# A sum over 12500 buckets on one core: chunks alternate between the halves of TensorE's array, and the multiplication by row becomes one loop over stage buffers

## The chip, the cores and the metric

The kernel runs on one core of one Trainium2 chip. The metric is device time in microseconds (us) of one execution; the median of three runs is given. TensorE multiplies, VectorE, ScalarE and GpSimd work elementwise, SyncE issues transfers, and 16 DMA engines carry them out.

## The reference

```python
# inputs: [512, 12500] float32 in 0..1, embeddings: [12500, 64] float32
out = jnp.matmul(inputs, embeddings)
s = jnp.sum(inputs, axis=-1, keepdims=True)
out = jnp.where(s > 0, out / s, jnp.zeros_like(out))
```

The result is a weighted mean of the embeddings for each of 512 rows: a product with a contraction over 12500 buckets, and the sum of the weights.

## The kernel before

The host packs both inputs into one array `packed` of 12500 buckets by 576 floats: 64 of the embedding (`DIM`), then the 512 weights (`ROWS`) of that bucket. A chunk is 128 buckets, one on each partition, 288 KB. 97 chunks and a rest of 84 buckets are read, 28.8 MB, in this order, all by SyncE's queue: the head (one chunk), a ring of three slots of six chunks that is filled four times (72 chunks), five blocks of 6, 4, 3, 2 and 1 chunks with buffers of their own (`shrinking`), eight single chunks (`tail`), and the rest in two pieces.

For head, ring and shrinking blocks, `multiply` holds the chunk's 64 embedding columns in TensorE and streams the weights: columns 0 to 63 of the array give the products of rows 0 to 255, columns 64 to 127 those of rows 256 to 511, both in the PSUM tensor `products`, embedding dimension by row. The sums of the weights of these chunks are made lane by lane (over chunks, not over partitions): VectorE adds two chunks at a time to `lane_acc` in PSUM, four of the six in a slot, and GpSimd adds the other two to `pool_acc`, one at a time. A slot is given back when TensorE, VectorE and GpSimd have each counted up `slot_used`; SyncE waits for all three and then issues the refill.

The tail works the other way round, by row. ScalarE copies `products` to `turned_in`, TensorE turns it with four transposes into `by_row` (row by dimension, with a column for the sum of weights), and `add_by_row` then adds each tail chunk: the weights of 64 rows are held, and 65 columns are streamed, a one and the 64 embedding columns, in eight calls a chunk. VectorE makes `lane_sum` from the accumulators, and TensorE adds it to the sum column between tail chunks 4 and 5. After the rest, VectorE looks at the sums of half 0 (greater than zero, reciprocal, choice), divides, and does the same for half 1; SyncE stores each half.

TensorE's whole program stands in a loop of two passes, in three parts:

```python
            with pe.Fori(0, 2) as run:
                with pe.If(run > 0):
                    ring_and_shrinking()
                with pe.If(run > 0):
                    turn_products()
```

In the first pass the conditions are false and nothing but branches is executed.

Of the kernel before, what the change touches and what calls it, by code (L numbers as in the profile page):

```python
# [13 lines left out]
WIDTH = DIM + ROWS  # L14
TILES = P // DIM
TILE_ROWS = ROWS // TILES
GROUPS = ROWS // P
TILE_GROUPS = GROUPS // TILES


CHUNKS = 6
SLOTS = 3
ROUNDS = 4
SHRINKING = [6, 4, 3, 2, 1]
FIRST_SHRUNK = [sum(SHRINKING[:i]) for i in range(len(SHRINKING))]
TAIL = 8
HEAD = P
RING_END = HEAD + ROUNDS * SLOTS * CHUNKS * P
# [3 lines left out]
assert 0 < REST <= P and GROUPS == TILES * TILE_GROUPS  # L32
# [3 lines left out]
VECTOR_CHUNKS = {6: 4, 4: 3, 3: 2, 2: 2, 1: 1}  # L36
# [9 lines left out]
RING_PAIRS = len(pairs(CHUNKS))  # L46
RING_POOL = CHUNKS - VECTOR_CHUNKS[CHUNKS]
POOL_ADDS = ROUNDS * SLOTS * RING_POOL + sum(n - VECTOR_CHUNKS[n] for n in SHRINKING)


def weighted_mean_kernel(nc, packed, out):
# [5 lines left out]
    with ExitStack() as ctx:  # L57
# [10 lines left out]
        ring = sb("ring", [P, SLOTS, CHUNKS, WIDTH])  # L68
# [3 lines left out]
        identity = sb("identity", [P, DIM])  # L72
        turned_in = sb("turned_in", [P, TILE_ROWS])
# [9 lines left out]
        by_row = psum("by_row", [P, TILES, ROWS])  # L83
        groups = by_row[:, :, 0:TILE_GROUPS * (DIM + 1)].rearrange("p t (h w) -> p t h w", w=DIM + 1)

        head_loaded = sem("head_loaded")
        slot_loaded = [sem(f"slot_loaded{s}") for s in range(SLOTS)]
        shrinking_loaded = [sem(f"shrinking_loaded{i}") for i in range(len(SHRINKING))]
        tail_loaded = [sem(f"tail_loaded{c}") for c in range(TAIL)]
        rest_loaded = [sem(f"rest_loaded{half}") for half in range(TILES)]  # L90
        slot_used = [sem(f"slot_used{s}") for s in range(SLOTS)]
# [5 lines left out]
        identity_step = sem("identity_step")  # L97
        ones_set = sem("ones_set")
        scale_cleared = sem("scale_cleared")
        products_done = sem("products_done")  # L100
        products_copied = sem("products_copied")
# [9 lines left out]
        def block_chunk(i, c):  # L111
            return shrinking[:, FIRST_SHRUNK[i] + c, :]

        @block.sync
        def _(sp):
            sp.dma_start(head[:, :], packed[0:HEAD, :]).then_inc(head_loaded, 16)  # L116
            for s in range(SLOTS):
                sp.dma_start(ring[:, s], rows_of(HEAD + s * CHUNKS * P, CHUNKS)).then_inc(slot_loaded[s], 16)  # L118
            with sp.Fori(1, ROUNDS) as r:  # L119
                for s in range(SLOTS):  # L120
                    sp.wait_ge(slot_used[s], r * READERS)
                    sp.dma_start(ring[:, s],  # L122
                                 rows_of((r * SLOTS + s) * (CHUNKS * P) + HEAD, CHUNKS)).then_inc(slot_loaded[s], 16)
# [7 lines left out]
            cut = DIM + TILE_ROWS  # L131
            sp.dma_start(rest[0:REST, 1:1 + cut], packed[TAIL_END:BUCKETS, 0:cut]).then_inc(rest_loaded[0], 16)
            sp.dma_start(rest[0:REST, 1 + cut:], packed[TAIL_END:BUCKETS, cut:]).then_inc(rest_loaded[1], 16)
            for half in range(TILES):
                sp.wait_ge(divided, 1 + half)
                own = slice(TILE_GROUPS * half, TILE_GROUPS * (half + 1))
                sp.dma_start(out[:, own, :], result[:, own, :]).then_inc(out_stored, 16)
# [3 lines left out]
        def _(pe):  # L141
            def multiply(chunk, start=False, stop=False):

                for t in range(TILES):
                    first = DIM + TILE_ROWS * t
                    mm = nc.tensor.matmul(products[DIM * t:DIM * (t + 1), 0:TILE_ROWS], chunk[:, 0:DIM],  # L146
                                          chunk[:, first:first + TILE_ROWS], start=start, stop=stop)
                return mm

            def add_by_row(half, held, streamed, width, stop=False):  # L150

                for h in range(TILE_GROUPS):
                    for t in range(TILES):
                        rows = P * (TILE_GROUPS * half + h) + DIM * t
                        mm = nc.tensor.matmul(groups[DIM * t:DIM * (t + 1), half, h, 0:width],  # L155
                                              held[:, rows:rows + DIM], streamed, start=False, stop=stop,
                                              skip_group_check=True)
# [158 lines left out]
```

## Time and profile before

| | |
|---|---|
| time, median of 3 runs | 78.92 us (78.76 to 79.34) |
| time of the profiled execution | 79.0 us |
| its span, first to last instruction | 77.2 us |
| TensorE matmul, weight load busy | 49.9 us, 30.2 us |
| VectorE, GpSimd, ScalarE busy | 41.3, 37.2, 1.7 us |
| data queue, share of 16 DMA engines | 91.5% of the span |
| read, mean rate | 28.80 MB, 375 GB/s |

The profile is of one execution; its clock starts at the first instruction, and the time is 1.8 us more than the span. Busy time says how long an engine worked, not whether anything waited for it. Matmuls overlap, so their summed durations are no measure of TensorE's pace; the distance between starts is.

### The profile page before, as it was taken

Reading aid. Unit: us, or ns where it says so; the run is one execution under the profiler, and the core shown is the slowest. Engines: PE = TensorE matmul, PEld = TensorE weight load, DVE = VectorE, ACT = ScalarE, POOL = GpSimd, SP = SyncE. Lnnn points to the kernel's source line nnn. Section 1 sums busy time; section 2 is a strip of 40 time slices with the busy share of each in tenths; the row PEclk is TensorE's granted clock in tenths of the full one; section 3 lists DMA queues with packets and bytes.
Section 4 is the critical chain, followed back from the end, with each engine's and each line's share of the span. In section 5 each row is a group of like instructions: output and inputs, shape, how many; then the busy total and the mean of one; then the engine's idle time right before and its main releaser. Section 6 shows DMA issues by size and latency. Waiting matters only on the chain.

```text
span 77.2 us, 1358 instructions
## 1 busy us (share of the span) xinstructions
PE 49.9 (65%) x520; PEld 30.2 (39%) x520; DVE 41.3 (54%) x43; ACT 1.7 (2%) x2; POOL 37.2 (48%) x39
## 2 busy tenths in 40 slices
PE   0004199967758493939394857758493999799920
PEld 0001055625344352616061624344352654398710
DVE  4030091937566483919192847556482978970060
ACT  6000000000000000000000000000000000100000
POOL 6100092846657482929293856657492976000000
PEclk9999999999999999999999999999999999999999
DMA  0999999989999999999999999999999999999002
GB/s 14 355 423 423 417 415 437 430 294 444 415 437 415 451 415 451 401 415 423 444 423 415 423 444 430 401 444 430 423 413 425 414 404 392 393 388 329 31 0 68
DMA packets 4230, 28.97 MB, mean 375 GB/s; under 512 B 476, under 2 KB 900, under 8 KB 2436
## 3 DMA queue, kind: packets, MB, share of 16 engines
q1 hardware_dynamic: 4228, 28.93, 91.5%
q8 instruction: 2, 0.03, 0.2%
HBM read 28.80 MB, written 0.13 MB: 375 GB/s over the span
## 4 chain that ended last, share of the span: by engine, by line
DMA 61%; SPq 18%; PE 13%; issue 2%; DVE 2%; DVEq 0%
DMA ring<-packed_dram 45%; DMA tail<-packed_dram 17%; SPq L130 13%; PE products L146 11%; SPq L126 3%; PE by_row L155 2%; SPq L118 1%; SPq L122 1%; DVE result L257 1%; SPq L116 1%; DVE scale L255 0%; DVE positive L250 0%; DVE inverse L252 0%; SPq L119 0%; DVEq L254 0%
## 5 line engine op out<-in xcount | busy, mean ns | idle before, releaser
L146 PE MATMUL products<-ring 128*64 128x256 f32 x288 | 35.3, 398 | 14.7 <-DMA ring<-packed_dram 14.7
L273 POOL TENSOR_TENSOR pool_acc<-ring,pool_acc 128x512 f32<-128x512 f32 x24 | 30.6, 1276 | 24.9 <-DMA ring<-packed_dram 24.0
L218 DVE TENSOR_TENSOR lane_acc<-ring,lane_acc 128x1024 f32<-128x1024 f32 x24 | 29.5, 1229 | 23.4 <-DMA ring<-packed_dram 23.0
L146 PEld LDWEIGHTS products<-ring 128*64 128x64 f32 x288 | 20.5, 143 | 29.9 <-DMA ring<-packed_dram 20.1
L218 DVE TENSOR_TENSOR lane_acc<-shrinking,lane_acc 128x1024 f32<-128x1024 f32 (+1 forms) x7 | 7.5, 1077 | 2.5 <-DMA shrinking<-packed_dram 2.2
L146 PE MATMUL products<-shrinking 128*64 128x256 f32 x64 | 7.7, 385 | 1.5 <-DMA shrinking<-packed_dram 1.5
L273 POOL TENSOR_TENSOR pool_acc<-shrinking,pool_acc 128x512 f32<-128x512 f32 x4 | 5.1, 1281 | 2.6 <-DMA shrinking<-packed_dram 2.6
L146 PEld LDWEIGHTS products<-shrinking 128*64 128x64 f32 x64 | 4.2, 136 | 4.9 <-DMA shrinking<-packed_dram 3.2
L146 PE MATMUL products<-head 128*64 128x256 f32 x4 | 1.1, 658 | 6.8 <-issue 6.8
L155 PE MATMUL by_row<-tail 128*64 128x65 f32 x128 | 4.8, 226 | 0.2
L155 PEld LDWEIGHTS by_row<-tail 128*64 128x64 f32 x128 | 4.2, 137 | 0.7 <-DMA tail<-packed_dram 0.6
L146 PEld LDWEIGHTS products<-head 128*64 128x64 f32 x4 | 0.3, 207 | 6.8 <-issue 6.8
L250 DVE TENSOR_SCALAR positive<-by_row 128x2 uint32<-128x2 f32 x2 | 0.3, 155 | 4.6 <-PE by_row L155 4.6
L218 DVE TENSOR_TENSOR lane_acc<-head,lane_acc 128x512 f32<-128x512 f32 x1 | 0.7, 697 | 2.1 <-DMA head<-packed_dram 2.1
L268 ACT COPY turned_in<-products 128x256 f32<-128x256 f32 x1 | 0.4, 372 | 65.1 <-PE products L146 65.1
L222 DVE MEMSET lane_acc<- 128x1024 f32 x1 | 0.9, 912 | 1.0 <-PEq L309 1.0
L268 ACT ACT_TABLE_LOAD x1 | 1.3, 1283 | 0.7 <-PEq L309 0.7
L181 PE MATMUL by_row<-identity,turned_in 64*128 64x64 f32 x4 | 0.3, 240 | 0.6 <-ACT turned_in L268 0.6
L243 DVE TENSOR_TENSOR lane_sum<-lane_sum,lane_acc 128x512 f32<-128x512 f32 x1 | 0.7, 686 | 0.0
L240 DVE TENSOR_TENSOR lane_sum<-pool_acc,lane_acc 128x512 f32<-128x512 f32 x1 | 0.7, 686 | 0.0
L276 POOL MEMSET pool_acc<- 128x512 f32 x1 | 0.5, 526 | 0.3 <-POOLq L309 0.3
L155 PE MATMUL by_row<-rest 84*64 84x65 f32 x16 | 0.6, 222 | 0.0
(16 smaller groups left out, 4.5 us busy)
## 6 DMA issues: line engine op xcount, KB each, us to landing
ring<-packed_dram SPq DMA_DIRECT2D x12, 1728.0 KB, 9.4
tail<-packed_dram SPq DMA_DIRECT2D x8, 288.0 KB, 17.8
shrinking<-packed_dram SPq DMA_DIRECT2D x1, 1728.0 KB, 13.0
shrinking<-packed_dram SPq DMA_DIRECT2D x1, 1152.0 KB, 15.4
shrinking<-packed_dram SPq DMA_DIRECT2D x1, 864.0 KB, 17.0
shrinking<-packed_dram SPq DMA_DIRECT2D x1, 576.0 KB, 18.0
head<-packed_dram SPq DMA_DIRECT2D x1, 288.0 KB, 3.2
shrinking<-packed_dram SPq DMA_DIRECT2D x1, 288.0 KB, 18.2
```

Source lines behind the costliest of these rows:

```text
L116: sp.dma_start(head[:, :], packed[0:HEAD, :]).then_inc(head_loaded, 16)
L118: sp.dma_start(ring[:, s], rows_of(HEAD + s * CHUNKS * P, CHUNKS)).then_inc(slot_loaded[s], 16)
L122: sp.dma_start(ring[:, s], rows_of((r * SLOTS + s) * (CHUNKS * P) + HEAD, CHUNKS)).then_inc(slot_loaded[s], 16)
L126: sp.dma_start(shrinking[:, first:first + n, :], rows_of(RING_END + first * P, n)).then_inc(shrinking_loaded[i], 16)
L130: sp.dma_start(tail[:, c, 1:], packed[at:at + P, :]).then_inc(tail_loaded[c], 16)
L146: mm = nc.tensor.matmul(products[DIM * t:DIM * (t + 1), 0:TILE_ROWS], chunk[:, 0:DIM], chunk[:, first:first + TILE_ROWS], start=start, sto ...
L155: mm = nc.tensor.matmul(groups[DIM * t:DIM * (t + 1), half, h, 0:width], held[:, rows:rows + DIM], streamed, start=False, stop=stop, skip_ ...
L218: nc.vector.tensor_tensor(lane_acc[:, 0:lanes, :], chunks, lane_acc[:, 0:lanes, :], ALU.add).then_inc(vector_added, 1)
L222: nc.vector.memset(lane_acc[:, :, :], 0.0).then_inc(sums_cleared, 1)
L257: nc.vector.tensor_tensor(result[:, own, :], groups[:, half, :, 1:], scale[:, own].unsqueeze(2).broadcast_to([P, TILE_GROUPS, DIM]), ALU.m ...
L268: nc.scalar.copy(turned_in[:, :], products[:, 0:TILE_ROWS]).then_inc(products_copied, 1)
L273: nc.gpsimd.tensor_tensor(pool_acc[:, :], chunk, pool_acc[:, :], ALU.add).then_inc(pool_added, 1)
```

## The change

- `multiply` makes one call a chunk: 64 columns of the array take all 512 rows, chunk c in half c % 2. The two halves of `products` then hold partial sums of the same rows. VectorE clears `products` and `by_row` at the start in place of start flags.
- The ring has 16 chunks in slots of 6, 5 and 5, filled five times (80 chunks); then come two blocks of three chunks, and ten tail chunks in place of eight.
- TensorE's two passes and its conditions go. The multiplication by row is one loop of four rounds over three stage buffers (`stage`), for twelve pieces: the ten tail chunks, the products ("turned", with a stacked identity streamed, which adds the two halves in the same step), and the lane sums ("lane", streamed against a one and 64 zeros). Ahead of TensorE, ScalarE copies chunks 0, 1, 2, 4, 6, 8 and the products into the buffers, VectorE chunks 3, 5, 7, 9 and the lane sums. `staged` and `stage_used` count for each buffer. The rest is read where it lands, as before.
- VectorE looks at the sums of half 1 before it divides half 0. ScalarE issues the store of half 1.

```diff
+SLOTS = [6, 5, 5]
+ROUNDS = 5
+SHRINKING = [3, 3]
+TAIL = 10
-VECTOR_CHUNKS = {6: 4, 4: 3, 3: 2, 2: 2, 1: 1}
+VECTOR_CHUNKS = {6: 4, 5: 3, 3: 2}
+BUFFERS = 3
+TURNED, LANE = "turned", "lane"
+STAGED = [0, TURNED, 1, 2, LANE, 3, 4, 5, 6, 7, 8, 9]
+STAGE_ROUNDS = len(STAGED) // BUFFERS
+BY_VECTOR = [3, 5, 7, 9]
+BY_SCALAR = [0, 1, 2, 4, 6, 8]
+FULL = 2
...
+            def multiply(chunk, tile):
+
+                return nc.tensor.matmul(products[DIM * tile:DIM * (tile + 1), :], chunk[:, 0:DIM], chunk[:, DIM:],
+                                        start=False, stop=False, skip_group_check=True)
...
+            pe.wait_ge(products_cleared, 1)
+            pe.wait_ge(head_loaded, 16)
+            multiply(head, 1)
+            with pe.Fori(0, ROUNDS) as r:
+                for s, n in enumerate(SLOTS):
+                    pe.wait_ge(slot_loaded[s], (r + 1) * 16)
+                    for c in range(SLOT_AT[s], SLOT_AT[s] + n):
+                        mm = multiply(ring[:, c, :], c % TILES)
+                    mm.then_inc(slot_used[s], 1)
+            for i, n in enumerate(SHRINKING):
+                pe.wait_ge(shrinking_loaded[i], 16)
+                for c in range(FIRST_SHRUNK[i], FIRST_SHRUNK[i] + n):
+                    mm = multiply(shrinking[:, c, :], c % TILES)
+            mm.then_inc(products_done, 1)
+
+            pe.wait_ge(by_row_cleared, 1)
+            pe.wait_ge(identity_step, 1 + TILES)
+            with pe.Fori(0, STAGE_ROUNDS) as r:
+                for b in range(BUFFERS):
+                    pe.wait_ge(staged[b], (r + 1) * FULL)
+                    for half in range(2):
+                        mm = add_by_row(half, stage[:, b, SUMMED:], stage[:, b, 0:SUMMED])
+                    mm.then_inc(stage_used[b], 1)
+            pe.wait_ge(ones_set, 2)
+            for half in range(2):
+                pe.wait_ge(rest_loaded[half], 16)
+                add_by_row(half, rest[0:REST, SUMMED:], rest[0:REST, 0:SUMMED]).then_inc(half_done, 1)
...
+            nc.vector.memset(products[:, :], 0.0).then_inc(products_cleared, 1)
             nc.vector.memset(lane_acc[:, :, :], 0.0).then_inc(sums_cleared, 1)
+            nc.vector.memset(by_row[:, :, 0:HALF_GROUPS * SUMMED], 0.0).then_inc(by_row_cleared, 1)
...
+            at = STAGED.index(LANE)
+            dve.wait_ge(stage_used[at % BUFFERS], at // BUFFERS)
+            dve.wait_ge(only_sums_set, 2)
+            nc.vector.tensor_copy(stage[:, at % BUFFERS, 0:SUMMED], only_sums[:, :]).then_inc(staged[at % BUFFERS], 1)
             dve.wait_ge(lanes_summed, 1)
+            nc.vector.tensor_tensor(stage[:, at % BUFFERS, SUMMED:], lane_sum[:, :], lane_acc[:, 1, :],
+                                    ALU.add).then_inc(staged[at % BUFFERS], FULL - 1)
+            for c in BY_VECTOR:
+                at = STAGED.index(c)
+                dve.wait_ge(stage_used[at % BUFFERS], at // BUFFERS)
+                dve.wait_ge(tail_loaded[c], 16)
+                nc.vector.tensor_copy(stage[:, at % BUFFERS, :], tail[:, c, :]).then_inc(staged[at % BUFFERS], FULL)
...
+            look_at_sums(0)
+            choose_scale(0)
+            look_at_sums(1)
+            divide(0)
+            choose_scale(1)
+            divide(1)
...
+            def stage_chunk(c):
+                at = STAGED.index(c)
+                if at >= BUFFERS:
+                    act.wait_ge(stage_used[at % BUFFERS], at // BUFFERS)
+                act.wait_ge(tail_loaded[c], 16)
+                nc.scalar.copy(stage[:, at % BUFFERS, :], tail[:, c, :]).then_inc(staged[at % BUFFERS], FULL)
+
+            act.wait_ge(ones_set, 2)
+            stage_chunk(BY_SCALAR[0])
             act.wait_ge(products_done, 1)
+            nc.scalar.copy(stage[:, TURNED_BUFFER, SUMMED:], products[:, :]).then_inc(staged[TURNED_BUFFER], FULL)
+            for c in BY_SCALAR[1:]:
+                stage_chunk(c)
+            act.wait_ge(divided, 2)
+            act.dma_start(out[:, own(1), :], result[:, own(1), :]).then_inc(out_stored, 16)
```

## Rows read from the trace of the kernel before

**Rows 1.** The page's chain of work that ended last, shares by engine.

```profile
DMA 61%; SPq 18%; PE 13%; issue 2%; DVE 2%; DVEq 0%
```

**Rows 2.** Windows: from:to, length, TensorE busy (matmuls), granted clock, DMA share, GB/s.

```profile
14.00:15.00 1.00, 1.00 (x12) 1.00 1.04 442
15.00:16.00 1.00, 1.00 (x12) 1.00 1.20 304
16.00:17.00 1.00, 0.69 (x8) 1.00 0.76 304
...
24.00:34.00 10.00, 6.45 (x56) 1.00 1.01 427
...
67.00:69.00 2.00, 1.44 (x40) 1.00 1.06 392
...
70.00:71.00 1.00, 0.93 (x34) 1.00 1.05 358
71.00:72.00 1.00, 0.88 (x29) 1.00 0.41 102
72.00:73.00 1.00, 0.97 (x30) 1.00 0.07 24
```

**Rows 3.** Timeline, start of the span: start, length, engine, line, tiles, count [idle before].

```profile
4.04 0.70 DVE L218 TENSOR_TENSOR lane_acc<-head,lane_acc 128x512 f32<-128x512 f32 x1 [2.09 <-DMA head<-packed_dram]
...
6.79 1.12 PE L146 MATMUL products<-head 128*64 128x256 f32 x4 [6.79 <-issue]
9.47 2.49 DVE L218 TENSOR_TENSOR lane_acc<-ring,lane_acc 128x1024 f32<-128x1024 f32 x2 [4.73 <-DMA ring<-packed_dram]
...
9.97 0.23 PEld L146 LDWEIGHTS products<-ring 128*64 128x64 f32 x2 [0.19 <-issue]
...
14.31 11.06 SPq L122 DMA_DIRECT2D ring<-packed_dram  x4
...
17.90 2.36 PEld L146 LDWEIGHTS products<-ring 128*64 128x64 f32 x24 [1.67 <-DMA ring<-packed_dram]
```

**Rows 4.** Instruction queue in windows 3.3:4.4 and 9:10.5: transfers, MB, share of 16 engines.

```profile
q8 instruction: 1, 0.02, 5.2%
...
q8 instruction: 1, 0.02, 4.0%
```

**Rows 5.** Timeline, end of the span, columns as in group 3.

```profile
67.96 1.96 PEld L155 LDWEIGHTS by_row<-tail 128*64 128x64 f32 x64
...
71.87 0.55 PEld L155 LDWEIGHTS by_row<-tail 128*64 128x64 f32 x16 [0.26 <-DMA tail<-packed_dram]
72.58 0.55 PEld L155 LDWEIGHTS by_row<-tail 128*64 128x64 f32 x16 [0.16 <-DMA tail<-packed_dram]
73.04 0.55 PEld L155 LDWEIGHTS by_row<-rest 84*64 84x64 f32 x16
...
73.62 0.16 DVE L250 TENSOR_SCALAR positive<-by_row 128x2 uint32<-128x2 f32 x1 [4.56 <-PE by_row L155]
...
74.89 0.29 DVE L257 TENSOR_TENSOR result<-by_row,scale 128x128 f32<-128x128 f32 x1
```

**Rows 6.** Groups by line: shapes, count, busy us, mean ns, idle before it.

```profile
L146 PE MATMUL products<-ring 128*64 128x256 f32 x288 | 35.3, 398 | 14.7 <-DMA ring<-packed_dram 14.7
L273 POOL TENSOR_TENSOR pool_acc<-ring,pool_acc 128x512 f32<-128x512 f32 x24 | 30.6, 1276 | 24.9 <-DMA ring<-packed_dram 24.0
L218 DVE TENSOR_TENSOR lane_acc<-ring,lane_acc 128x1024 f32<-128x1024 f32 x24 | 29.5, 1229 | 23.4 <-DMA ring<-packed_dram 23.0
...
L222 DVE MEMSET lane_acc<- 128x1024 f32 x1 | 0.9, 912 | 1.0 <-PEq L309 1.0
...
L240 DVE TENSOR_TENSOR lane_sum<-pool_acc,lane_acc 128x512 f32<-128x512 f32 x1 | 0.7, 686 | 0.0
...
L268 ACT COPY turned_in<-products 128x256 f32<-128x256 f32 x1 | 0.4, 372 | 65.1 <-PE products L146 65.1
```

More of the change, by code:

```diff
@@ L100, in weighted_mean_kernel @@
         products_done = sem("products_done")
-        products_copied = sem("products_copied")
+        staged = [sem(f"staged{b}") for b in range(BUFFERS)]
+        stage_used = [sem(f"stage_used{b}") for b in range(BUFFERS)]
         half_done = sem("half_done")
@@ L109, in weighted_mean_kernel, with own @@
         block = ctx.enter_context(nc.Block())
-        def block_chunk(i, c):
-            return shrinking[:, FIRST_SHRUNK[i] + c, :]
+        def own(half):
+            return slice(HALF_GROUPS * half, HALF_GROUPS * (half + 1))
         @block.sync
@@ L141, in _ @@
         def _(pe):
[L142 to L147, printed above, removed]
-                return mm
[L150 to L157, printed above, removed]
-                return mm
@@ new lines, in add_by_row @@
+            def add_by_row(half, held, streamed):
+                for h in range(HALF_GROUPS):
+                    for t in range(TILES):
+                        rows = P * (HALF_GROUPS * half + h) + DIM * t
+                        mm = nc.tensor.matmul(groups[DIM * t:DIM * (t + 1), half, h, :], held[:, rows:rows + DIM],
+                                              streamed, start=False, stop=False, skip_group_check=True)
+                return mm
+            pe.wait_ge(products_cleared, 1)
@@ L226, in _ @@
             with dve.Fori(0, ROUNDS) as r:
-                for s in range(SLOTS):
+                done = 1
+                for s, n in enumerate(SLOTS):
                     dve.wait_ge(slot_loaded[s], (r + 1) * 16)
-                    for i, (a, b) in enumerate(pairs(CHUNKS)):
-                        add(ring[:, s, a:b, DIM:], b - a, (r * SLOTS + s) * RING_PAIRS + (i + 2))
+                    for a, b in pairs(n):
+                        done += 1
+                        add(ring[:, SLOT_AT[s] + a:SLOT_AT[s] + b, DIM:], b - a, r * sum(ROUND_PAIRS) + done)
                     dve.sem_inc(slot_used[s], 1)
-            adds = 1 + ROUNDS * SLOTS * RING_PAIRS
+            adds = 1 + ROUNDS * sum(ROUND_PAIRS)
             for i, n in enumerate(SHRINKING):
```

162 lines of the change are left out of this document (58 added, 104 removed).

## The prediction

> **What bounds the kernel now.** I read the chain that ended last first [rows 1]. The DMA queue and the transfers are 79% of it, TensorE 13%. Then the windows [rows 2]: from 24 to 34 us the 16 DMA engines are busy all the time and bring 427 GB/s, while TensorE is busy 6.45 of 10 us. So the transfer of 28.8 MB is the bound, and a change of the arithmetic counts only where it moves a transfer or lies behind the last one. Three places matter.
>
> First, the early dip. The ring holds 18 chunks, so 19 with the head are asked for at once. The first refill is issued at 14.31, after TensorE has finished slot 0 (acted on at 9.47) [rows 3]. From 15 to 17 us only 304 GB/s arrive in place of 442: 2 x 138 KB, or 0.62 us of transfer, are lost [rows 2]. TensorE is slow there: at 9.97 to 10.40 two weight loads take 0.43 us, which is 0.85 us for the four of a chunk, against 24 in 2.36 us (0.4 a chunk) at 17.90; the granted clock reads 1.00, the 2.4 GHz level, in all windows shown, so the pace and not the clock row tells it. It had nearly no work before.
>
> Second, the end. The queue brings 392 GB/s until 69 us, 358 in 70 to 71, but then 102 and 24 GB/s for two whole microseconds [rows 2]. Most DMA engines are done soon after 71; a few laggards bring the last bytes some 1.3 us later (1.2 to 1.5), and a transfer counts as landed only when its last engine is done. What makes an engine late: two transfers of the instruction queue [rows 4]. Their shares are 5.2% of 16 engines in a window of 1.1 us (0.92 us) and 4.0% in one of 1.5 us (0.96 us), so each holds one engine for nearly 1 us. The first lies in the time in which TensorE ran its program once without work: VectorE took the head at 4.04, TensorE only at 6.79, and what it waited for is no transfer of data [rows 3].
>
> Third, behind the last transfer: tail chunk 7 is taken at 72.58, the rest at 73.04, the first look at sums begins at 73.62, the last division ends at 75.18 (74.89 + 0.29) [rows 5], and the stores fill the span to 77.2. The profiled execution took 79.0, 1.8 more than its span and 0.08 over the median of 78.92; I add to 79.0.
>
> **The instruction program.** The dry pass goes, and the straight program shrinks from 154 matmul calls (2 head, 36 ring, 32 shrinking, 4 turning, 64 tail, 8 sums, 8 rest) to 55 (1, 16, 6, 24, 8). A call is two loads and two matmuls: 72 ring chunks, two calls each, give 288 of either [rows 6]. So some 610 instructions become 220. I take it that neither fetch is needed then. TensorE can take the head at about 4 us; the gain there is nothing, since slot 0 lands later. But slot 0 is itself held up by the engine that made the first fetch: it should be complete 0.9 us sooner, at about 8.6. The Trainium skill ("Runtime: NRT & Kernel Launch", Instruction fetch mechanics) says that a taken branch to a target outside the two 16 KiB pages at hand forces a fetch by DMA; the two fetches of 0.02 MB agree. The same section gives TensorE 128 KiB, by which neither kernel would fetch; the trace speaks against that.
>
> **The ring is 16 chunks, in slots of 6, 5, 5.** It runs dry two chunks sooner: 2 x 0.69 us (0.295 MB at 427 GB/s) = 1.38. The refill comes 0.9 sooner, so the dip grows by 0.5 for the engines that were on time (0 to 1.4 as bounds). Later rounds are safe: a slot of 5 is used up within 2.6 us of landing (two GpSimd adds of 1.28 [rows 6]), and the other two slots cover over 6.8 us.
>
> **TensorE on chunks.** Before, a chunk is 2 halves x 256 rows; now one half x 512, and the next chunk takes the other half. The stream per half and the alternation of halves stay, so I take 0.43 to 0.47 us a chunk as now, with up to 0.4 more at the end of a slot with an odd count. That lies beside the transfers: slot 0's 6 chunks in 2.9 to 3.2 of its 11 us round. VectorE's new clears (512 and 260 elements) stand before 4 us; at the rate of the clear of 1024 in 0.91 [rows 6] they add 0.7 to a start at 1.04, so they are done by 2.7.
>
> **Smaller pieces.** Transfers of one chunk go at 392, not 427 GB/s [rows 2]: 0.75 us, not 0.69. There is one more of them (11 for 10), and three more chunks go in blocks of 3 (0 us to the 0.06 each); slots of 5 are unseen. I add 0.15 (0 to 0.3).
>
> **The last data.** Engines on time end 1.3 before 72.58, plus 0.5, plus 0.15: tail chunk 9 is taken at 71.9, 0.65 sooner than chunk 7 now. Bounds: 71.3 and, if the laggards stay, 73.0.
>
> **Staging.** Each tail chunk is copied (577 elements) before TensorE reads it. For the last one, by VectorE, that lies wholly on the path. No such copy is in the trace; the nearest rows are the add of 512 in 0.69 (with 65 more elements at 1.04 ns, the slope from 686 to 1229, 0.75) and the clear at 0.89 ns an element, 0.51 [rows 6]. I take 0.6, between them, plus 0.05 for one more semaphore. The Trainium skill ("VectorE: DVE Perf Modes", The perf-mode tier table) has fp32 copies within SBUF at 2x, 2048 elements in 1227 ns; my estimate from it is 0.46 for 577, and the sum below would be 0.14 lower.
>
> Does TensorE keep up with the 12 staged pieces? The second block of 3 lands 10 tail chunks (7.5 us) before the last, at 64.4; three chunks and their latency end by 66.3. ScalarE's copy of 512 products (0.37 for 256 [rows 6]; 0.6 to 0.74) makes "turned" ready at 66.9. A piece takes TensorE 0.49 (64 loads in 1.96 [rows 5]); a buffer comes round after a copy of 0.65, 0.7 of matmuls (0.55 of loads [rows 5] and the end of the last matmul) and two semaphores, 1.45 for three pieces, 0.48 each. Behind "turned" stand nine pieces ahead of chunk 9: 66.9 + 10 x 0.49 = 71.8. Chunk 9 is staged at 72.5, so there is 0.7 us of slack. VectorE's wait for "turned" to leave its buffer (67.6) stands ahead of two writes (0.2 + 0.69) for "lane" and then chunks 3, 5, 7 and 9; that gives "lane" at 68.5, about its turn. The two pieces more than before and the full "turned" and "lane" (16 matmuls each) are in the twelve.
>
> **Division.** VectorE now looks at half 1 before it divides half 0, which fills the waits of 0.1 to 0.2 us for its own semaphores: 0.07 off the end. The second store goes out from ScalarE; the first had been issued 0.7 us ahead of it anyway, so nothing.
>
> **Sum.** -1.3 (laggards) + 0.5 (dip) + 0.15 (pieces) + 0.65 (last copy) - 0.07 = -0.07: 78.9.
>
> **Rivals.** (a) The gain stays: the dip is no deeper than now and the copy takes 0.51: -1.3 + 0.15 + 0.56 - 0.07 = -0.66, 78.3; with no cost of pieces and laggards of 1.5, 78.0. For it: the on-time engines may be fed before they are dry. Against: two chunks less in a ring that already ran dry.
> (b) Slower: the fetches stay, so the program does not do what it says. Slot 0 is then taken at 9.47, the refill stays at 14.3, and the ring dries 1.38 sooner. Engines on time end at 71.3 + 1.4 + 0.15 = 72.85, laggards near 73.0: +0.45 + 0.65 - 0.07 = +1.0, 80.0. It decides if a fetch of 0.9 us holds an engine before slot 0 is complete. Against: 220 instructions are fewer than the first part of the old program, which ran without such a wait after 6.79.
> (c) The staging cannot keep up: from 0.56 us a piece on, TensorE's queue is what ends last. At 0.64 a piece (a ScalarE copy near 1 us, or an extra pause at each wait) chunk 9 starts at 73.3, not 72.5: 79.7.
> (d) The halves do not overlap when they work on different chunks: 0.86 a chunk, 5.2 us for a slot of 6 that lands in 4.1; TensorE is the bound, and 87 chunks end past 83 us: near 92.
>
> **Chances.** The sum as forecast (78.4 to 79.5) 0.43, (a) 0.29, (b) 0.17, (c) 0.09, (d) 0.02. What a measurement here can tell from no change is 1%: 78.13 and 79.71. Half of (a) and 0.09 of the forecast's own spread lie below; most of (b), half of (c), (d) and 0.02 of the forecast above: 0.24, 0.52, 0.24. The range takes in (a)'s lower bound and (b): 77.9 to 80.1.
>
> **What would show it.** No instruction fetch in the queues; TensorE on the head at 4, slot 0 taken near 8.6; first refill near 13.4 and a dip of about 1.1 us; GB/s falling to nothing within half a microsecond instead of two; chunk 9's copy from 71.9 of 0.6; TensorE idle before it. The forecast is wrong if the laggards have another cause than the fetches, or if the dip hits the very engine that ends last.

## The result: 2.6% slower

The changed kernel takes 81.53 us (median of 4, 80.86 to 84.25) against 78.94 for the kernel before on the same chip: 1.0255 times as long, 95% interval 1.0199 to 1.0311. On another chip it was 1.0287 (1.0188 to 1.0385). The forecast of 78.9 and its range up to 80.1 are missed, on the slow side. Some executions of these kernels are slow ones, over 1.5% above the fastest of the same kernel (here the one of 84.25): ratios and intervals leave them out, medians and ranges take in all. The profiled execution took 81.62 us with a span of 79.4; before it was 79.0 and 77.2.

**The profile after.** First the page: the slices of granted clock and GB/s, the instruction queue (transfers, MB, share) and the chain by engine, which answers to [rows 1].

```profile
PEclk9999999999955999999999999999999999999999
GB/s 22 314 425 416 419 423 441 92 292 432 371 447 400 451 386 418 390 406 423 412 418 415 418 429 429 455 411 426 423 435 414 420 412 388 390 391 387 69 0 66
...
q8 instruction: 1, 0.02, 0.1%
...
DMA 57%; PE 31%; SPq 2%; ACT 2%; issue 2%; DVE 1%; ACTq 0%; DVEq 0%
```

One instruction transfer is left of two; it starts at 74.44. Slice 8 (13.9 to 15.9 us) has 92 GB/s: a hole much deeper than before. Windows of TensorE, columns as in [rows 2], and windows 14 to 17 and 70 to 75 answer to that group:

```profile
14.00:15.00 1.00, 1.00 (x4) 1.00 0.22 92
15.00:16.00 1.00, 1.00 (x6) 1.00 0.63 134
16.00:17.00 1.00, 1.00 (x8) 1.00 0.81 207
17.00:18.00 1.00, 1.00 (x8) 1.00 0.85 359
...
24.00:25.00 1.00, 1.00 (x4) 0.50 0.98 403
...
73.00:74.00 1.00, 1.00 (x42) 1.00 0.92 283
74.00:75.00 1.00, 1.00 (x38) 1.00 0.13 33
```

From 14 to 18 us 928 KB are short of 430 GB/s, 2.2 us of transfer, where before 0.62 were lost. At the other end the data stop within a microsecond or so (the forecast had half of one), but at 74, where before they thinned out after 71. The start of the span, columns as in [rows 3]:

```profile
3.76 1.94 PE L161 MATMUL products<-head 128*64 128x512 f32 x2 [3.76 <-DMA head<-packed_dram]
...
10.17 0.24 PEld L161 LDWEIGHTS products<-ring 128*64 128x64 f32 x2 [0.62 <-issue]
11.03 0.24 PEld L161 LDWEIGHTS products<-ring 128*64 128x64 f32 x2 [0.62 <-issue]
...
14.44 0.24 PEld L161 LDWEIGHTS products<-ring 128*64 128x64 f32 x2 [0.62 <-issue]
...
9.24 2.49 DVE L204 TENSOR_TENSOR lane_acc<-ring,lane_acc 128x1024 f32<-128x1024 f32 x2 [4.83 <-DMA ring<-packed_dram]
...
16.36 1.96 DVE L204 TENSOR_TENSOR lane_acc<-ring,lane_acc 128x1024 f32<-128x1024 f32 x2 [1.70 <-DMA ring<-packed_dram]
21.50 2.49 DVE L204 TENSOR_TENSOR lane_acc<-ring,lane_acc 128x1024 f32<-128x1024 f32 x2 [3.18 <-DMA ring<-packed_dram]
...
14.87 11.68 SPq L141 DMA_DIRECT2D ring<-packed_dram  x4
```

TensorE takes the head as soon as it has landed (3.76, before 6.79). Its pairs of loads on slot 0 are 0.86 us apart to the end of the slot, so the slot, landed at 9.24, is given back at 14.87, 5.63 us later (before 4.84). By then only 1.49 us are left until the last slot of the first filling has landed (16.36). The next slot of six chunks lands 5.14 us after that, where an unbroken stream takes 4.14. The end of the span, columns as in [rows 5]:

```profile
69.56 6.15 PEld L169 LDWEIGHTS by_row<-stage 128*64 128x64 f32 x192 [1.78 <-ACT stage L279]
75.62 0.55 PEld L169 LDWEIGHTS by_row<-rest 84*64 84x64 f32 x16
...
74.52 0.46 DVE L244 COPY stage<-tail 128x577 f32<-128x577 f32 x1 [0.55 <-DMA tail<-packed_dram]
...
77.15 0.29 DVE L260 TENSOR_TENSOR result<-by_row,scale 128x128 f32<-128x128 f32 x1
...
67.54 1.28 ACT L279 ACT_TABLE_LOAD   x1 [67.54 <-DMA tail<-packed_dram]
68.84 0.67 ACT L279 COPY stage<-tail 128x577 f32<-128x577 f32 x1
```

**Where 2.62 us come from**, with the forecast's figures. "Last chunk" is the last tail chunk when an engine takes it.

| stretch | before | after | change | forecast |
|---|---|---|---|---|
| last chunk taken | 72.58 | 74.52 | +1.94 | -0.65 |
| from there to TensorE on the rest | 0.46 | 1.10 | +0.64 | +0.65 |
| from there to the end of the last division | 2.14 | 1.82 | -0.32 | -0.07 |
| from there to the end of the span | 2.02 | 1.96 | -0.06 | 0 |
| time less span | 1.8 | 2.2 | +0.42 | 0 |

1.94 of the 2.62 us lie ahead of the last chunk. VectorE's first add on each slot shows when it lands, and a chunk takes 0.69 us in an unbroken stream. The last ring slot before landed at 55.12 with 73 chunks in; eight more make 60.64. After, 81 chunks are in at 62.50: 1.86 late already. The first adds on the last ring slot, first before, then after, and those on two slots of the third round after:

```profile
55.12 2.49 DVE L218 TENSOR_TENSOR lane_acc<-ring,lane_acc 128x1024 f32<-128x1024 f32 x2 [1.65 <-DMA ring<-packed_dram]
...
62.50 1.96 DVE L204 TENSOR_TENSOR lane_acc<-ring,lane_acc 128x1024 f32<-128x1024 f32 x2 [1.51 <-DMA ring<-packed_dram]
...
33.01 2.49 DVE L204 TENSOR_TENSOR lane_acc<-ring,lane_acc 128x1024 f32<-128x1024 f32 x2 [2.17 <-DMA ring<-packed_dram]
36.91 1.96 DVE L204 TENSOR_TENSOR lane_acc<-ring,lane_acc 128x1024 f32<-128x1024 f32 x2 [1.41 <-DMA ring<-packed_dram]
```

So the loss is made in the ring: slot 0 lands 0.23 sooner, and then landings are 0.20 and 1.00 us over the stream's time up to the first refill's, 0.47 and 0.45 in rounds two and three (at 25.42 and 36.91), and none after; before there was one such excess, 0.15.

### The profile page after: what moved, and what is told of

It reads as the page before. It is cut to its first block, busy times and chain, and to the rows that moved or that the text cites. A ratio compares the mean times of both kernels' runs of the same rounds, so it can differ in the third digit from the quotient of the medians.

```text
span 79.4 us, 1152 instructions
## 1 busy us (share of the span) xinstructions
PE 56.9 (72%) x382; PEld 20.4 (26%) x382; DVE 40.7 (51%) x51; ACT 5.6 (7%) x8; POOL 42.1 (53%) x45
## 4 chain that ended last, share of the span: by engine, by line
DMA 57%; PE 31%; SPq 2%; ACT 2%; issue 2%; DVE 1%; ACTq 0%; DVEq 0%
DMA ring<-packed_dram 43%; PE products L161 23%; DMA tail<-packed_dram 15%; PE by_row L169 8%; ACT L279 1%; SPq L145 1%; ACT stage L279 1%; SPq L141 1%; SPq L133 1%; DVE result L260 0%; DVE scale L255 0%; DVE positive L248 0%; DVE inverse L250 0%; SPq L137 0%; ACTq L278 0%
## 5 line engine op out<-in xcount | busy, mean ns | idle before, releaser
L161 PE MATMUL products<-ring 128*64 128x512 f32 x160 | 45.0, 663 | 14.6 <-DMA ring<-packed_dram 14.6
L293 POOL TENSOR_TENSOR pool_acc<-ring,pool_acc 128x512 f32<-128x512 f32 x30 | 38.1, 1270 | 24.8 <-DMA ring<-packed_dram 23.7
L204 DVE TENSOR_TENSOR lane_acc<-ring,lane_acc 128x1024 f32<-128x1024 f32 (+1 forms) x30 | 31.5, 1051 | 28.5 <-DMA ring<-packed_dram 28.0
L161 PEld LDWEIGHTS products<-ring 128*64 128x64 f32 x160 | 12.6, 149 | 47.8 <-DMA ring<-packed_dram 26.7
L169 PE MATMUL by_row<-stage 128*64 128x65 f32 x192 | 6.3, 225 | 0.9 <-ACT stage L279 0.9
L169 PEld LDWEIGHTS by_row<-stage 128*64 128x64 f32 x192 | 6.1, 138 | 1.9 <-ACT stage L279 1.8
L279 ACT ACT_TABLE_LOAD x1 | 1.3, 1283 | 67.5 <-DMA tail<-packed_dram 67.5
L279 ACT COPY stage<-tail 128x577 f32<-128x577 f32 x6 | 4.0, 675 | 1.5 <-PE by_row L169 1.5
L161 PE MATMUL products<-shrinking 128*64 128x512 f32 x12 | 3.9, 606 | 0.2 <-DMA shrinking<-packed_dram 0.2
L293 POOL TENSOR_TENSOR pool_acc<-shrinking,pool_acc 128x512 f32<-128x512 f32 x2 | 2.5, 1266 | 0.4 <-POOL pool_acc L293 0.3
L161 PEld LDWEIGHTS products<-shrinking 128*64 128x64 f32 x12 | 1.0, 136 | 2.3 <-DMA shrinking<-packed_dram 1.3
## 6 DMA issues: line engine op xcount, KB each, us to landing
tail<-packed_dram SPq DMA_DIRECT2D x10, 288.0 KB, 12.3
shrinking<-packed_dram SPq DMA_DIRECT2D x2, 864.0 KB, 10.5
```

The lines of the kernel that those rows point to most:

```text
L161: return nc.tensor.matmul(products[DIM * tile:DIM * (tile + 1), :], chunk[:, 0:DIM], chunk[:, DIM:], start=False, stop=False, skip_group_c ...
L204: nc.vector.tensor_tensor(lane_acc[:, 0:lanes, :], chunks, lane_acc[:, 0:lanes, :], ALU.add).then_inc(vector_added, 1)
L279: nc.scalar.copy(stage[:, at % BUFFERS, :], tail[:, c, :]).then_inc(staged[at % BUFFERS], FULL)
L293: nc.gpsimd.tensor_tensor(pool_acc[:, :], chunk, pool_acc[:, :], ALU.add).then_inc(pool_added, 1)
```

## The experiments

**First set: what makes the hole, and does it matter?** My theory was that the first refill comes too late for 16 chunks in flight because TensorE holds slot 0 at half pace. Three rivals stood beside it: the ring's size and the pace apart, ScalarE's table load, and something else in the new form.

`e1_awake`: TensorE is kept busy between head and slot 0.

```diff
             multiply(head, 1)
+            for i in range(8):
+                t = i % TILES
+                nc.tensor.matmul(awake[DIM * t:DIM * (t + 1), :], head[:, 0:DIM], head[:, DIM:],
+                                 start=True, stop=True, skip_group_check=True)
```

> The changed kernel, with eight extra matmul calls on the head into an unused PSUM bank, so that TensorE works from 3.8 us until slot 0 lands. Theory A (the late refill is the loss: in the changed kernel TensorE took slot 0 from 9.26 to 14.8 at half pace, and the DMA rate fell to 92, 134, 207 and 359 GB/s from 14 to 18 us): the refill goes out near 12.5, the dip shrinks from 2.2 us of transfer to under 1, and the time falls by 1.2 to 2 us, to 79.5 to 80.3. Theory B (the loss is in the staged loop, which starts after a table load of 1.28 us on ScalarE and is bound by TensorE's own queue): the data come sooner but the loop ends as late as before, within 0.3 us of 81.5.

80.49 us, ratio 1.0115 (1.0000 to 1.0231). Its windows, and then two landings of its second and third round:

```profile
14.00:15.00 1.00, 0.62 (x2) 1.00 1.13 396
...
71.00:72.00 1.00, 1.00 (x40) 1.00 0.53 113
72.00:73.00 1.00, 0.98 (x30) 1.00 0.04 14
...
26.53 1.96 DVE L210 TENSOR_TENSOR lane_acc<-ring,lane_acc 128x1024 f32<-128x1024 f32 x2 [1.50 <-DMA ring<-packed_dram]
31.10 2.49 DVE L210 TENSOR_TENSOR lane_acc<-ring,lane_acc 128x1024 f32<-128x1024 f32 x2 [2.62 <-DMA ring<-packed_dram]
```

The refill leaves at 12.48, slot 0 is held 4.14 us, the hole is gone, and the excess of the next landing is 0.21. So with this ring the pace makes the hole, though the ratios of e1 and of the changed kernel (1.0255, from 1.0199) are not fully apart. Not every loss goes with it: the six chunks at 31.10 took 4.57 us for 4.14, though their refill had left at 22.63, 3.90 us ahead of the slot at 26.53. Late engines are still there at the end (113 and 14 GB/s). The one fetch left starts at 71.46 here and takes 1.27 us, with the last transfers under way; more of this below.

`e2_ring18`: 18 chunks in the changed form.

```diff
-SLOTS = [6, 5, 5]
-ROUNDS = 5
-SHRINKING = [3, 3]
+SLOTS = [6, 6, 6]
+ROUNDS = 4
+SHRINKING = [5, 3, 3, 3]
```

> The changed kernel with the ring back at 18 chunks (three slots of 6, four rounds; then blocks of 5, 3, 3 and 3). Theory A: two more chunks are in flight when TensorE finishes slot 0 at half pace, so 1.4 us of the dip are covered: 80.1 to 80.5. Theory A' (the half pace alone, not the ring, makes the loss): refill still near 14.9 but ring dry only at 15.3, so nearly all of it goes, 79.8. Theory B: within 0.3 us of 81.5.

80.83 us (79.54 to 81.23; traced, 80.54). The hole in the windows is shallow (373 GB/s from 14 to 17), yet the slot after 16.54 landed at 22.55, 1.87 late. The mean rate hides it; a late engine that sets the landing would do this, but no row shows single engines. Eighteen chunks alone did not cure it in the traced execution; another of the four took 79.54.

`e3_table`: a copy of one column by ScalarE at the start, so that the table is loaded there.

```diff
+            act.wait_ge(warm_set, 1)
+            nc.scalar.copy(warm[:, 1:2], warm[:, 0:1])
             act.wait_ge(ones_set, 2)
             stage_chunk(BY_SCALAR[0])
```

> The changed kernel with one tiny ScalarE copy at the start, so that the table is loaded near 1 us and not between the landing of tail chunk 0 and its copy. Theory A: TensorE starts on the stages 0.9 to 1.3 us sooner, but the last chunk lands at 74.5 whatever the loop does, so only the 0.1 to 0.2 us that TensorE's queue still lagged there goes: 81.3 to 81.5. Theory B: the whole loop moves by 0.9 to 1.3 us: 80.3 to 80.6.

82.11 us (81.17 to 83.82; traced, 81.17). TensorE's loop began at 67.93, not 69.56, and then waited for data; the landing after the first filling was 1.18 late. The load is real, 1.28 us, but nearly hidden while the data are this late: from the last chunk taken to TensorE on the rest it is 0.97 us here and 1.10 in the changed kernel, so 0.13 at most came of it there.

`e4_before_ring16`: the kernel before, with only its ring made [6, 5, 5].

```diff
-CHUNKS = 6
-SLOTS = 3
-ROUNDS = 4
-SHRINKING = [6, 4, 3, 2, 1]
+SLOTS = [6, 5, 5]
+ROUNDS = 5
+SHRINKING = [3, 2, 2, 1]
```

> The kernel before with the changed kernel's ring alone: slots of 6, 5 and 5 chunks, five rounds, then blocks of 3, 2, 2 and 1. Everything else, the pass without work and the direct multiplication of the tail too, is as before. If the smaller ring alone makes the loss: refill at 14.3, ring dry 1.4 us sooner, plus 1.0 to 1.4 us: 80.0 to 80.4. If it needs the longer half pace of the changed kernel as well: plus 0.3 to 0.7. If the ring does not matter: 78.9 within 0.2.

81.73 us (79.71 to 82.84; traced, 81.72). The refill leaves at 14.94. Windows:

```profile
14.00:15.00 1.00, 1.00 (x12) 1.00 0.18 69
15.00:16.00 1.00, 1.00 (x12) 1.00 0.57 129
```

and VectorE's first adds on the last slot of the first filling and on the next:

```profile
16.52 1.96 DVE L221 TENSOR_TENSOR lane_acc<-ring,lane_acc 128x1024 f32<-128x1024 f32 x2 [1.46 <-DMA ring<-packed_dram]
21.66 2.49 DVE L221 TENSOR_TENSOR lane_acc<-ring,lane_acc 128x1024 f32<-128x1024 f32 x2 [3.19 <-DMA ring<-packed_dram]
```

The same hole and the same 1.0 us, in the old program with its dry pass, its two fetches and no staging. But this trace is of one of three executions at 81.7 to 82.8; the fourth took 79.71, level with the kernel before beside it, which has executions at 82.05 and 82.50 of its own. So the new ring can make the hole in the old program; that it costs the old program time is not shown.

**Second set: take the hole away.** `e5_ring24` gives the changed kernel four slots of six.

```diff
+SLOTS = [6, 6, 6, 6]
+ROUNDS = 3
+SHRINKING = [5, 3, 3, 3]
```

> The changed kernel with a ring of 24 chunks (four slots of 6, three rounds; then blocks of 5, 3, 3 and 3), the staged loop as it is. Theory A (the ring dries because TensorE, at half pace or not, gives slot 0 back too late): 25 chunks are in flight for 17 us, the refill at 14 to 15 us comes in time, there is no dip under 380 GB/s before the end, and a slow TensorE no longer costs transfers; 79.1 to 79.6, and little spread. Theory B (staging is the loss): still over 81. What is left over the kernel before would be the last copy of 0.46 us with its semaphore.

79.37 us, ratio 1.0036 (0.9998 to 1.0075). Windows:

```profile
14.00:15.00 1.00, 1.00 (x6) 1.00 1.03 442
...
70.00:71.00 1.00, 1.00 (x42) 1.00 0.66 199
71.00:72.00 1.00, 1.00 (x39) 1.00 0.05 7
```

VectorE's first adds on the last ring slot, its last copy and last division:

```profile
53.78 2.49 DVE L204 TENSOR_TENSOR lane_acc<-ring,lane_acc 128x1024 f32<-128x1024 f32 x2 [1.64 <-DMA ring<-packed_dram]
...
71.28 0.46 DVE L244 COPY stage<-tail 128x577 f32<-128x577 f32 x1 [0.47 <-PE by_row L169]
...
74.38 0.29 DVE L260 TENSOR_TENSOR result<-by_row,scale 128x128 f32<-128x128 f32 x1 [0.27 <-DVE scale L255]
```

No hole although slot 0 is still held for 5.62 us. The last ring slot lands at 53.78, 1.34 sooner than before's 55.12 with the same 73 chunks: that is the forecast's -1.3, found whole. Then the chain turns over: chunk 9's copy waits for TensorE, not for a transfer. TensorE's loop ran without a pause from 66.42, so it is what ends last.

`e6_before_ring24` is the kernel before with four slots of six (blocks 6, 4, 3, 2, 1 kept).

> The kernel before with the ring of 24 chunks (four slots of 6, three rounds) and nothing else changed. Theory A: its own dip (0.62 us of transfer) goes and slower executions of it vanish, 0.3 to 0.6 us under the kernel before. If the engines that end late set the end whatever the dip: within 0.2 us of the kernel before.

79.41 us, ratio 1.0027 (0.9996 to 1.0058). The hole is filled, 250 KB more from 14 to 17 us, and nothing is won: the last ring slot lands at 55.12, exactly as before, as it would if the late engine was never dry.

`e7_before_no_dry_pass` takes the loop of two passes and its conditions from the kernel before.

> The kernel before without TensorE's pass without work; nothing else. If the instruction fetches make the late DMA engines (my step in the prediction): the fetch before 5 us goes, TensorE takes the head near 4, and the data rate at the end drops in under 1 us; but the later pages are then fetched when TensorE runs into them, which may stall it. If the late engines come from the start of the queues: the long end stays with rates near 100 and 25 GB/s. If an early head with an idle stretch behind it makes TensorE's half pace last longer, slot 0 is given back near 15, not 14.3, and the dip is wider: plus 0.3 to 0.8 us.

79.79 us (79.05 to 83.91), ratio 1.0015 (0.9979 to 1.0050). VectorE's adds on the last slot of the first filling and on the next:

```profile
16.65 2.49 DVE L214 TENSOR_TENSOR lane_acc<-ring,lane_acc 128x1024 f32<-128x1024 f32 x2 [1.64 <-DMA ring<-packed_dram]
22.78 2.49 DVE L214 TENSOR_TENSOR lane_acc<-ring,lane_acc 128x1024 f32<-128x1024 f32 x2 [3.64 <-DMA ring<-packed_dram]
```

There are two fetches still, now at 63.68 and 72.00. Slot 0 lands at 8.38, 1.09 sooner; but it is held 5.62, the refill leaves at 14.00, and the slot after 16.65 lands 1.99 late. What the fetch cost is taken back by the hole, and 0.7 us more in this execution (79.81 us); the ratio shows no difference.

`e8_ring24_table_direct` has four slots of six, the early table load, and the last three tail chunks read where they land:

```diff
+STAGED = [0, TURNED, 1, 2, LANE, 3, 4, 5, 6]
+DIRECT = [7, 8, 9]
...
+            for c in DIRECT:
+                pe.wait_ge(tail_loaded[c], 16)
+                for half in range(2):
+                    add_by_row(half, tail[:, c, SUMMED:], tail[:, c, 0:SUMMED])
```

> The changed kernel with the ring of 24, the table loaded at the start, and tail chunks 7, 8 and 9 multiplied where they land, as the rest is; the staged loop has nine pieces in three rounds. Theory A: the copy of 0.46 us leaves the end of the path, 0.4 to 0.6 us under the same with twelve staged pieces; 78.5 to 79.0, level with the kernel before or 0.3 us under it. Theory B: the loop's own pace is the bound, so the last pieces wait for TensorE all the same and it is level with e5.

78.82 us, ratio 0.9957 (0.9929 to 0.9984).

**Third set: size or lead; load or copy.** `e9_slots_of_4` keeps the changed kernel and its 16 chunks, but in four slots of four (VectorE 3, GpSimd 1 in each), so that slot 0 is complete and used up sooner.

```diff
+SLOTS = [4, 4, 4, 4]
+VECTOR_CHUNKS = {4: 3, 3: 2}
```

> The changed kernel with the same ring of 16 chunks cut into four slots of 4 (five rounds; VectorE adds three of the four, GpSimd one). Theory A (what counts is how long before the queue runs dry the first refill goes out): slot 0 lands near 7, is given back after 4 chunks at half pace near 10.8, 3 us before the 17 chunks in flight are through at 14; no dip, 79.3 to 79.9. Rival (16 chunks are too few whatever the slots): the dip stays, 81 to 81.6.

78.98 us, ratio 0.9932 (0.9888 to 0.9977). The refill leaves at 10.85. VectorE's adds on the last two slots of the first filling and on the next:

```profile
12.52 1.96 DVE L204 TENSOR_TENSOR lane_acc<-ring,lane_acc 128x1024 f32<-128x1024 f32 x2 [0.83 <-DMA ring<-packed_dram]
15.30 1.96 DVE L204 TENSOR_TENSOR lane_acc<-ring,lane_acc 128x1024 f32<-128x1024 f32 x2 [0.82 <-DMA ring<-packed_dram]
18.10 1.96 DVE L204 TENSOR_TENSOR lane_acc<-ring,lane_acc 128x1024 f32<-128x1024 f32 x2 [0.84 <-DMA ring<-packed_dram]
```

The same 16 chunks, no hole, and every slot of the whole ring 2.78 to 2.80 after the one before. So 16 chunks in flight are enough. What this edit changes at the start is how long before they are all in the first refill leaves: 4.45 us, for 1.3 to 1.5 in the changed kernel.

`e10_ring24_table` and `e11_ring24_direct` take the two additions of e8 apart.

> The changed kernel with the ring of 24 and the table loaded at the start, all twelve pieces staged. In e5 the table load put TensorE's start on the stages back to 66.4 and the last pieces waited for TensorE, not for data. If the table load is most of the gain of e8: 78.8 to 79.0. If the copy of the last chunk is: 79.1 to 79.4, level with e5.

> The changed kernel with the ring of 24 and tail chunks 7, 8 and 9 read where they land, the table still loaded between the landing of tail chunk 0 and its copy. If the copy of the last chunk is most of the gain of e8: 78.8 to 79.0. If the late start of the loop is: 79.2 to 79.4, level with e5, as TensorE's queue ends last either way.

e10: 80.11 us, ratio 1.0100 (1.0054 to 1.0146); e11: 78.60, ratio 0.9895 (0.9845 to 0.9946). The early load gained nothing, and e10 came out slower than e5, though their intervals just overlap (1.0054 and up, 1.0075 and down). In its trace the last copy waits 1.74 us for chunk 9, taken at 72.17, where e5 had it in hand by 71.28:

```profile
72.17 0.46 DVE L246 COPY stage<-tail 128x577 f32<-128x577 f32 x1 [1.74 <-DMA tail<-packed_dram]
...
74.90 0.29 DVE L262 TENSOR_TENSOR result<-by_row,scale 128x128 f32<-128x128 f32 x1 [0.27 <-DVE scale L257]
```

TensorE's fetch is the likely reason (fifth set). With the table loaded early TensorE's loop starts at 65.41 for 66.42 in e5, and TensorE's fetch at 69.17 for 70.21. It takes 1.1 us, while tail chunks are still on their way. A pause of 0.27 us ahead of the last division stands in e5 too, and in both the store took 2.1 us to land, against 1.6 to 1.7 elsewhere.

`e12_changed_again` is the changed kernel as it is, in the same set.

> The changed kernel itself beside the others on one chip. Theory A: 81.2 to 81.8 (2 to 3% over the kernel before), a granted clock of 0.98 or less, a first refill between 13.4 and 14.9 and a second slow stretch of TensorE near 22 us in most executions.

81.37 us, ratio 1.0287 (1.0188 to 1.0385). Slot 0 lands at 8.27, the refill leaves at 13.89, and the slot after 15.18 lands at 20.74: 1.42 late.

**Fourth set.** `e13_ring24_direct_pad` is e11 with eight one-element clears ahead on VectorE, to see whether the pause of 0.27 us goes with where VectorE's program stands.

> e11 (ring of 24, tail chunks 7 to 9 read where they land) with eight clears of one element on VectorE at the start, done before the head lands. If the pause of 0.26 us before the last division and the stores of 2.1 us come from where VectorE's program is at that point, they appear here: 79.1 to 79.4. If they belong to the twelve staged pieces, they do not: level with e11, 78.5 to 78.7.

78.93 us, ratio 0.9961 (0.9933 to 0.9989). A pause of 0.24 appears ahead of the second reciprocal, where e11 has none. So such a pause can come with nothing but eight small instructions ahead, and the twelve pieces aren't needed for it; the long stores did not come back.

`e14_slots4_direct` joins e9's slots to e8's direct chunks; `e15_before_slots4` gives those slots to the kernel before.

> e9 (ring of 16 in slots of 4) with tail chunks 7 to 9 read where they land. If the staged copy of the last chunk costs its 0.46 us and a semaphore on the path: 0.4 to 0.6 us under e9, 78.4 to 78.6, the lowest of all. If late DMA engines set the end and the copy lies in their shade: level with e9.

> The kernel before with the ring of 16 chunks in slots of 4 (five rounds; then blocks of 3, 2, 2 and 1). If the lead of the first refill decides and the size of the ring does not: no dip, and none of the executions at 82 that the kernel before has; median 79.0 to 79.4. If 16 chunks are too few for it: 80 and more, as e4.

e14: **78.16 us, ratio 0.9864 (0.9832 to 0.9897)**, better than either kernel. e15: 79.39 us, ratio 1.0016 (0.9995 to 1.0037). Better slots give the old program nothing, as in e6.

**Fifth set: the fetch at the end.** `e16_slots4_table_direct` is e14 with e3's early table load; `e17_slots4_direct_again` is e14 unchanged, beside it.

> e14 with the one-column ScalarE copy at the start, so that the table load is at 0.75 us and TensorE's loop over the stage buffers starts about 1.1 us sooner (near 65.4, not 66.5). The fetch theory: TensorE's one instruction fetch goes with the loop (e14: loop 66.52, fetch 72.08, after the last data; e10, with the early load: fetch 69.17, and chunk 9 late). Here it comes near 71.0, before the last transfers are done, holds one DMA engine for about 1.1 us, and the last tail chunk or the rest is then read with a wait for a transfer: TensorE on the rest at 72.9 to 73.4 for 72.53, time 78.5 to 79.1. The rival: the late chunk 9 of e10 was not the fetch's doing, and the early load is harmless or a little good: no such wait, the rest at 72.4 to 72.6, time 78.0 to 78.4, as e14 beside it.

> e14 once more, beside e16 on the same chip: 78.1 to 78.5 us, fetch near 72.1, no wait for a transfer at the end. Both theories expect the same.

e16: **77.45 us, ratio 0.9794 (0.9755 to 0.9833)**, the best of all; e17: 78.29, 0.9877 (0.9845 to 0.9909). Both of my expectations of e16 were wrong. TensorE's loads at the end, first e17:

```profile
66.80 4.68 PEld L170 LDWEIGHTS by_row<-stage 128*64 128x64 f32 x144 [1.77 <-ACT stage L284]
71.39 1.49 PEld L170 LDWEIGHTS by_row<-tail 128*64 128x64 f32 x48
72.79 0.56 PEld L170 LDWEIGHTS by_row<-rest 84*64 84x64 f32 x16
```

and e16:

```profile
66.29 4.13 PEld L172 LDWEIGHTS by_row<-stage 128*64 128x64 f32 x128 [0.40 <-ACT stage L293]
70.33 1.49 PEld L172 LDWEIGHTS by_row<-tail 128*64 128x64 f32 x48
71.73 0.55 PEld L172 LDWEIGHTS by_row<-rest 84*64 84x64 f32 x16
```

In e17 TensorE has no pause from 66.80 to the end: its start, set by the table load, is the bound. The early load brings the rest forward by 1.06 us and the time by 0.84. The fetch came at 71.33, when the data were all but in, so it did no harm, and the run doesn't test it by that. It does give the kernel to hold e10 against. From the last ring slot (or where 81 chunks would be in) to chunk 9 taken: at most 11.9 us in e16 (read at about 71.3 without a wait), 12.0 in the changed kernel, 12.1 in e12, 12.0 in e3, with the fetch at the last data or behind them; 12.3 in e2, with the fetch 1.15 us ahead of chunk 9; 12.5 in e1, 12.6 in e9 and e10, with the fetch 1.35 us or more ahead. So a fetch in the last transfers goes with some 0.5 us. That is eight kernels in agreement, not one edit that moves the fetch alone, and e5 marks the limit: its fetch at 70.21 came 1.07 us ahead of chunk 9's copy, and chunk 9 was in by 12.0 all the same.

**One table from all of them.** The lead is the time from the first refill's issue to the landing of the last slot of the first filling; the excess is how much longer than 0.69 us a chunk the next landing took.

| kernel | slot 0 lands | held | lead | excess |
|---|---|---|---|---|
| changed; again (e12) | 9.24; 8.27 | 5.63; 5.62 | 1.49; 1.29 | 1.00; 1.42 |
| e4, before with 6, 5, 5 (an execution of 81.72) | 9.63 | 5.31 | 1.58 | 1.00 |
| e3, early table | 8.84 | 4.56 | 2.36 | 1.18 |
| e7, before without dry pass | 8.38 | 5.62 | 2.65 | 1.99 |
| e2, 18 chunks | 8.26 | 5.62 | 2.66 | 1.87 |
| e1, TensorE kept busy | 8.34 | 4.14 | 2.78 | 0.21 |
| before | 9.47 | 4.84 | 3.57 | 0 |
| e9, e14 to e17, slots of four | 6.4 to 8.1 | 3.9 | 4.4 to 4.5 | 0 |
| e5, e6, e8, e10, e11, e13, 24 chunks | 8.2 to 9.6 | 4.5 to 5.6 | 6.8 to 7.9 | 0 |

At this landing every kernel with 3.57 us or more of lead lost nothing, every one with 2.78 or less lost 0.2 to 2.0. Below that the lead does not order the sizes. In later rounds it does not even tell whether there is a loss. With slots of 6, 5 and 5 another 0.9 us is lost there in the changed kernel (0.9 in e12, 1.0 in e3, 0.6 in e1), in landings whose refills mostly left 3.8 to 4.3 us before the slot ahead of them landed; the one that landed at 33.01 had left at 26.22, 2.65 us before, and was on time. The rings of four and of six chunks a slot lose nothing there, e9 with the same 16 chunks among them. Why is open.

## Why the prediction was wrong

**The transfers as the bound, the places that matter:** right. **The fetches:** the early ones are gone, and where nothing else interferes the ring ends 1.34 us sooner (e5) for a forecast of 1.3. But "neither fetch is needed" is wrong by one: a single fetch stays, near the end. In the profile after it starts 0.08 us ahead of chunk 9's copy and costs nothing; in e1, e9 and e10 some 0.5 us goes with it. Slot 0, forecast at 8.6, landed at 8.23 to 8.48 in the changed form (e1, e2, e5, e8, e10 to e13), but at 9.24 in the profiled execution and 8.84 in e3, both without a fetch near; which engine's first packets are late there was not followed up.

**The dip, "+0.5 for the engines that were on time": this is the step that failed.** It became 1.2 us of late landings up to the first refill's (1.4 in e12), and with those of later rounds, priced at nothing, 2.1 (2.3 in e12); that put the last chunk at 74.52 for a forecast of 71.9 and a bound of 73.0. Three things were wrong in it. I held slot 0 for 4.8 us, the old row; the new TensorE stayed at half pace to the end of the slot, 5.6 us (4.5 to 4.9 in e3, e8, e10 and e13), and e7 shows the same in the old form once TensorE need not wait for its fetch. I priced the dip from the old windows and added the two missing chunks, as if the loss grew with them; the table shows a cliff between leads of 3.57 and 2.78 at that landing. And I took the gain of the fetches and the cost of the dip as two terms. They are one: the old dip of 0.62 us cost nothing (e6 fills it and gains nothing), and without the fetch the dip costs more than the fetch did (e7: 1.09 won, 1.99 lost). My reading is that the late engine that the first fetch made set the landings and was never dry, and that without it all run dry together; no row shows single engines. By that reading the prediction's last sentence, that the dip might hit the very engine that ends last, is what happened; it had no price and no chance.

**"Later rounds are safe":** missed. Two landings in rounds two and three were 0.47 and 0.45 late (0.22 and 0.64 in e12), 0.9 of the 1.94 us. TensorE, idle from 19.27 to 21.52, worked at a granted clock of 0.50, the 1.2 GHz level, from 22 to 25, and held the slot from 21.50 to 26.22. Whether that made the 0.45 isn't shown: e1 has excesses of 0.43 and 0.17 in later rounds at a clock of 1.00.

**TensorE on chunks:** right, 0.43 us a chunk at full pace (pairs of loads start at 15.25, 15.68, 16.11); rival (d) is out.

**Smaller pieces, +0.15:** from the end of the ring to the last chunk 0.08 was lost; not resolved further.

**The last copy, +0.65:** 0.64, in part by luck. The copy was 0.46, not 0.6. The Trainium skill ("VectorE: DVE Perf Modes", The perf-mode tier table) gave 0.46 by my estimate, and the trace agrees, with 461 ns. Of the other 0.18, 0.05 is the semaphore (0.97 us from chunk to rest in e1, e2, e3, e9 and e10, where 0.46 was before), and 0.13 is TensorE, still on the piece before: the 192 loads run without a pause, where the forecast had it idle ahead of the copy.

**Staging, slack 0.7:** the pace was right (192 loads in 6.15 us, 0.51 a piece; forecast 0.49), the start was not. It was to be 66.9, and ScalarE's table load of 1.28 us stood between its wait and its first copy, which I had not listed: in the old kernel that load is at 0.75 us. In the changed kernel it is hidden but for those 0.13 us, since the data are late too (e3); in e5, where they are not, the loop is the bound, which is rival (c) by another way. The Trainium skill ("ScalarE: Activation LUTs", What ACT_TABLE_LOAD costs) gives 1283 ns for the load and 1380 ns of drain for a switch; the load agrees, and of a drain nothing is seen: the copy starts 1.30 after the load's start. With the data in time it costs 0.84 us in one pair (e16 against e17) and nothing in two others (e10 against e5, e8 against e11). Reading the last three chunks directly is worth 1.4% (e11 against e5: 0.9895 and 1.0036), and perhaps 0.7% (e14 against e9: 0.9864 and 0.9932, with intervals that overlap).

**Division, -0.07:** -0.32. From the first look at sums to the end of the last division it took 1.56 us (73.62 to 75.18) and takes 1.24 (76.20 to 77.44): 0.25 us more than the one filled wait of the forecast.

**Around the span, taken as unchanged:** +0.42. The time less the span is 1.74 to 1.86 in all runs of the kernel before, 2.15 to 2.23 in eight of nine of the changed one. It is 2.2 in e6 and e9 too and 1.8 in e4, e7 and e14 to e17, so it is neither the new program nor the ring alone. The cause is open.

**The rivals.** (a) gave 78.3 for the gain that stays, and needed a dip as before; e5 had none and came to 79.4, as staging then bound it. (b) had a fetch ahead of slot 0; there is none. Apart from (d) no case went above 80.1.

## What to carry to other kernels

- For a ring that feeds the bound, compute the lead: when the last of the first filling lands, less when the first refill can leave. Smaller slots raise it at no cost in memory (e9: 2.4 us off the changed kernel, same 16 chunks), more than two extra chunks in large slots do (e2). Compute it for the first round, as TensorE may still run at half pace there; but a lead that was enough there (3.57) is no promise for later rounds (e1: 3.90, and 0.43 lost).
- Two effects on the same queue are not summed. Ask when each block lands; a mean rate hides it in both directions (e6: hole filled, nothing won; e2: shallow hole, 1.9 us lost).
- A one-off cost such as ScalarE's table load belongs in front of the first wait: behind it, it held TensorE on the rest back by 1.06 us and the time by 0.84 once the data were on time (e17 against e16). Measure it all the same: in e10 and e8 it brought nothing.

## What was not expected of the hardware

- A slot's landing can be 1.9 to 2.0 us late while 16 engines together lose little (e2: 373 GB/s for three microseconds).
- TensorE's pace was half (0.86 us a chunk for 0.43) for 5 us at the start with a granted clock that reads 1.00; the later stretch at half pace reads 0.50. Eight extra calls ahead of slot 0 bring the full pace from its first chunk (e1).
- An instruction fetch of 0.02 MB keeps one of 16 DMA engines busy for 0.92 to 1.38 us, and without the early one slot 0 lands 1.09 us sooner (9.47 before, 8.38 in e7). From e5 to e10 the late fetch moved with TensorE's loop (66.42 and 70.21, 65.41 and 69.17), between e14 and e17, the same kernel, it did not (66.52 and 72.08, 66.80 and 71.49).
- 0.4 us outside the span come and go with the program, steady to 0.2 us for each kernel but for one execution each of e9 and e12 (over 3.2).
